# Scan stage of a state-space layer: time-major inputs moved off VectorE, C products in their place, and another place for the output accumulators in PSUM

## The diff under test

VectorE makes no time-major inputs behind those of turn 0. GpSimd makes the four tiles of state j = 0 for turns 1 and 2 and three of them from turn 3 on, where ScalarE makes the fourth. VectorE takes nine C products instead of six, and each comes directly behind its scan, where it came behind the next scan. The work that takes a PSUM pair is listed in one order (ITEMS), each item takes the pair that has been free longest, and the output accumulators take a pair ahead of step 26 and keep it: steps 26 to 31 share two pairs, and the projection of the first two channel tiles is put between their transposes. The late step sizes on GpSimd come one step earlier, and the turning of the late inputs (`turn`) is listed behind step 11, its copy on ScalarE behind step 13.

```diff
@@ -228,3 +228,2 @@
     BX_PAIRS = (4, 2, 6)
-    AHEAD = len(BX_PAIRS)
     LAG = 2
@@ -233,5 +232,4 @@
     YB = bank[0:2]
-    OUT_BANKS = (2, 3)
-    BY_VECTOR = (0, 7, 14, 21, NK - 3, NK - 1)
-    STEP_SIZES_AT, TURN_AT = 4, 10
+    BY_VECTOR = (0, 5, 9, 13, 17, 21, 25, NK - 3, NK - 1)
+    ITEMS = [*range(4), "delta", *range(4, 12), "turn", *range(12, 26), "out", *range(26, NK)]
     C_RING = 3
@@ -303,17 +301,11 @@
 
-        def bx_item(k):
-
-            return k + (k >= STEP_SIZES_AT) + (k >= TURN_AT)
-
-        def step_of(item):
-
-            if item in (STEP_SIZES_AT, TURN_AT + 1):
-                return None
-            return item - (item > STEP_SIZES_AT) - (item > TURN_AT + 1)
-
-        def item_bank(item):
-            return BX_PAIRS[item % AHEAD]
+        place, before, holds = {}, {}, list(zip(BX_PAIRS, [None] * len(BX_PAIRS)))
+        for item in ITEMS:
+            place[item], before[item] = holds.pop(0)
+            if item != "out":
+                holds.append((place[item], item))
+        OUT_BANKS = (place["out"], place["out"] + 1)
 
         def bx_bank(k):
-            return pair_bank(item_bank(bx_item(k)))
+            return pair_bank(place[k])
 
@@ -356,4 +348,5 @@
 
-        VECTOR_SHARE = [(0, 0), (0, 1)]
-        POOL_TILES = slice(2, ST)
+        def pool_tiles(n):
+            return slice(0 if n < 3 else 1, ST)
+
         SCALAR_SHARE = [(1, 0), (1, 1)], [(1, 2), (1, 3)]
@@ -427,3 +420,3 @@
                 sp.wait_ge(S["timed_pool"], NH - 1)
-                sp.wait_ge(S["timed_vector"], NH + 1)
+                sp.wait_ge(S["timed_vector"], GROUP)
                 sp.wait_ge(S["sum_done"], GROUP * NP + 2)
@@ -449,5 +442,5 @@
                         pool.wait_ge(S["bx_psum"], GROUP * (n - 1))
-                    nc.gpsimd.tensor_tensor(timed[:, n % 2, POOL_TILES, :, 0, :],
-                                            dx_time[:, n // NP, POOL_TILES, :].rearrange("p s (b d) -> p s b d", d=DB),
-                                            free_bcast(free_bcast(b_time[:, POOL_TILES, J * (n % NP)], 2, DB), 2,
+                    nc.gpsimd.tensor_tensor(timed[:, n % 2, pool_tiles(n), :, 0, :],
+                                            dx_time[:, n // NP, pool_tiles(n), :].rearrange("p s (b d) -> p s b d", d=DB),
+                                            free_bcast(free_bcast(b_time[:, pool_tiles(n), J * (n % NP)], 2, DB), 2,
                                                        GROUP * NB),
@@ -472,4 +465,4 @@
                             S["hc_pool"], 1)
-                    if k in (5, 6):
-                        late_step_size(k - 3)
+                    if k in (4, 5):
+                        late_step_size(k - 2)
                     if k % GROUP and (k + 5) // GROUP < NH:
@@ -559,3 +552,3 @@
                         act.wait_ge(S["bx_psum"], GROUP * (n - 1))
-                    time_inputs(scalar_times, n, VECTOR_SHARE[:n % 2 if part else 0] + SCALAR_SHARE[part]).then_inc(S["timed_scalar"], 1)
+                    time_inputs(scalar_times, n, SCALAR_SHARE[part] + [(0, 0)][:part if n > 2 else 0]).then_inc(S["timed_scalar"], 1)
 
@@ -576,9 +569,9 @@
                         for t in (2, 3):
-                            magnitude(t, bank[item_bank(STEP_SIZES_AT) + t - 2])
+                            magnitude(t, bank[place["delta"] + t - 2])
                     if k in (4, 5):
                         log_of_one_plus(k - 2)
-                    if k == TURN_AT + 1:
+                    if k == 13:
                         act.wait_ge(S["dx_time_psum"], 3)
                         nc.scalar.copy(dx_time[:, 1, :, :].rearrange("p s (q d) -> p q s d", q=GROUP),
-                                       pair_bank(item_bank(TURN_AT + 1)).rearrange("p q (s d) -> p q s d", s=ST)).then_inc(
+                                       pair_bank(place["turn"]).rearrange("p q (s d) -> p q s d", s=ST)).then_inc(
                             S["dx_time_late"], 1)
@@ -656,9 +649,2 @@
 
-                def late_inputs(n):
-                    if n == NP:
-                        dve.wait_ge(S["dx_time_late"], 1)
-                    if n >= 2:
-                        dve.wait_ge(S["bx_psum"], GROUP * (n - 1))
-                    time_inputs(vector_times, n, VECTOR_SHARE[n % 2:]).then_inc(S["timed_vector"], 1)
-
                 positive_part(0, bank[4])
@@ -675,3 +661,2 @@
                 first_inputs(1)
-                late_inputs(1)
 
@@ -695,12 +680,9 @@
                                                  0.0, ALU.mult, ALU.add).then_inc(S["scan_done"], 1)
-                    if k - 1 in BY_VECTOR:
-                        weigh(k - 1)
+                    if k in BY_VECTOR:
+                        weigh(k)
                     if k == 3:
                         for t in (2, 3):
-                            positive_part(t, bank[item_bank(STEP_SIZES_AT) + t - 2])
-                    if k % GROUP == 0 and 2 <= k // GROUP + 2 < NH:
-                        late_inputs(k // GROUP + 2)
+                            positive_part(t, bank[place["delta"] + t - 2])
                     if k in (GROUP * NP + 1, GROUP * NP + 2):
                         gate(k - GROUP * NP - 1)
-                weigh(NK - 1)
                 for t in range(2, DT):
@@ -778,3 +760,2 @@
                         pe.wait_ge(S["timed_pool"], n)
-                        pe.wait_ge(S["timed_vector"], n + 2)
                     for i in range(NB):
@@ -835,32 +816,34 @@
                 pe.wait_ge(S["dp_diag"], DT)
-                for item in range(AHEAD, NK + 2):
-                    read = step_of(item - AHEAD)
-                    if read is not None:
-                        wait_bank_read(pe, read)
-                    elif item - AHEAD == STEP_SIZES_AT:
+                summed = 0
+                ready_pieces = [(t, pair) for t in range(2) for pair in range(2)]
+                for item in ITEMS[len(BX_PAIRS):]:
+                    read = before[item]
+                    if read == "delta":
                         pe.wait_ge(S["abs_done"], DT)
                         pe.wait_ge(S["relu_done"], DT)
-                    else:
+                    elif read == "turn":
                         pe.wait_ge(S["dx_time_late"], 1)
-                    if item == STEP_SIZES_AT:
+                    else:
+                        wait_bank_read(pe, read)
+                    if item == "delta":
                         for t in (2, 3):
-                            project_delta(t, bank[item_bank(item) + t - 2])
-                    elif item == TURN_AT + 1:
+                            project_delta(t, bank[place[item] + t - 2])
+                    elif item == "turn":
                         for t in (2, 3):
-                            ins = turn_dx(t, bank[item_bank(item) + t - 2])
+                            ins = turn_dx(t, bank[place[item] + t - 2])
                         ins.then_inc(S["dx_time_psum"], 1)
+                    elif item == "out":
+                        pe.wait_ge(S["out_loaded"], 16)
+                        for st in range(2):
+                            nc.tensor.matmul(out_tile(st), ident[:, :], x[:, st, :], start=(st == 0), stop=False,
+                                             skip_group_check=True)
                     else:
-                        state_inputs(step_of(item))
-                    if read is not None and read >= LAG:
-                        state_sum(read - LAG)
-                state_sum(NK - 5)
-                pe.wait_ge(S["out_loaded"], 16)
-                wait_bank_read(pe, NK - 3)
-                for st in range(2):
-                    nc.tensor.matmul(out_tile(st), ident[:, :], x[:, st, :], start=(st == 0), stop=False,
-                                     skip_group_check=True)
-                for t in range(2):
-                    for pair in range(2):
-                        project_out(t, pair)
-                for k in range(NK - 4, NK):
+                        state_inputs(item)
+                        if item > ITEMS[ITEMS.index("out") - 1] and ready_pieces:
+                            project_out(*ready_pieces.pop(0))
+                    while isinstance(read, int) and summed <= read - LAG:
+                        state_sum(summed)
+                        summed += 1
+                assert not ready_pieces
+                for k in range(summed, NK):
                     state_sum(k)
@@ -869,3 +852,3 @@
                         project_out(t, pair)
-                warm_up(nc, bank[7], ident, 16)
+                warm_up(nc, bank[place[NK - 1]], ident, 16)
         m.end_phase()
```

More of the change, by code:

```diff
@@ L841, in _ @@
                         pe.wait_ge(S["abs_done"], DT)
                         pe.wait_ge(S["relu_done"], DT)
-                    else:
-                        pe.wait_ge(S["dx_time_late"], 1)
-                    if item == STEP_SIZES_AT:
+                    elif read == "turn":
```

(8 more changed lines are left out.)

## The computation

```python
def _L0_attn_a_ref(x, W_in, conv_w, conv_b, W_x, W_dt, b_dt, A_log, Dp, W_out):
    # 512 inner channels, 16 states; in front: projection, causal convolution, silu
    ...
    delta = jax.nn.softplus(delta @ W_dt.T + b_dt)
    A = -jnp.exp(A_log)
    deltaA = jnp.exp(delta[..., None] * A)
    BX = delta[..., None] * Bm[:, :, None, :] * xc[..., None]
    ...
    _, hs = jax.lax.associative_scan(combine, (deltaA, BX), axis=1)   # h[t] = deltaA[t] * h[t-1] + BX[t]
    y = jnp.einsum('bldn,bln->bld', hs, Cm) + Dp * xc
    out = y * jax.nn.silu(z) @ W_out.T
    return out
```

## Baseline

| | us |
|---|---|
| time, median of 3 runs (lowest, highest) | 611.05 (609.62, 612.47) |
| the profiled execution's own time | 609.31 |
| its span, slowest core; all cores | 607.6; 592.1 to 607.6 |
| VectorE busy over the span | 212.3 (35%) |
| ScalarE busy | 174.2 (29%) |
| GpSimd busy | 137.7 (23%) |
| TensorE matmul busy | 480.8 (79%) |
| DMA of expert weights on the chain that ended last | 12% of the span |

### Profiler output for the unedited kernel

The page is one execution under the profiler, slowest core; times in us unless marked ns, Lnnn a source line. Parts: engine busy times, 40 slices in busy tenths (PEclk is TensorE's granted clock), DMA queues, the critical chain, the costliest instruction groups (busy, mean ns, idle before and its releaser), DMA issues. The chain is left out here.

```text
span 607.6 us, 10853 instructions; the slowest of 8 cores (592.1 to 607.6 us)
## 1 busy us (share of the span) xinstructions
PE 480.8 (79%) x4719; PEld 260.0 (43%) x4719; DVE 212.3 (35%) x342; ACT 174.2 (29%) x321; POOL 137.7 (23%) x160
## 2 busy tenths in 40 slices
PE   7987967989999977565999995865779997454697
PEld 6434434434673422121445573764556432111253
DVE  2559879899430000000006749411252000000000
ACT  1566947768021000000013577010121101000010
POOL 0005588679010000000006515700000100000000
PEclk8885767778889997777799996798799999776799
DMA  6860982515779999999962030199809999999993
GB/s 156 286 179 2 271 282 70 174 36 180 270 239 283 322 343 341 340 344 325 340 182 71 6 70 2 48 314 321 292 6 320 274 341 342 334 331 339 342 349 117
DMA packets 37008, 139.46 MB, mean 230 GB/s; under 512 B 10944, under 2 KB 13568, under 8 KB 22880
## 3 DMA queue, kind: packets, MB, share of 16 engines
q1 hardware_dynamic: 36960, 138.76, 70.3%
HBM read 136.59 MB, written 1.11 MB: 227 GB/s over the span
## 5 line engine op out<-in xcount | busy, mean ns | idle before, releaser
L1115 PE MATMUL psum<-expert_slot,moe_merged 128*1 128x512 f32 x512 | 67.7, 676 | 34.0 <-DMA expert_slot<-in_w 34.0
L169 PE MATMUL psum<-ident 128*128 128x128 f32 x459 | 72.5, 310 | 9.5 <-PEq L63 4.4
L984 ACT ACTIVATE moe_xln_then_hidden<-psum 128x1024 f32<-128x1024 f32 x16 | 16.4, 1025 | 215.2 <-PE psum L1115 198.9
L1160 PE MATMUL psum<-expert_slot,moe_hidden_t 128*1 128x256 f32 x768 | 58.5, 426 | 15.9 <-DMA expert_slot<-in_w 15.3
L169 PEld LDWEIGHTS psum<-ident 128*128 128x128 f32 x459 | 58.9, 159 | 17.1 <-issue 11.9
L694 DVE TENSOR_TENSOR_SCAN ring<-ring,psum 128x1024 f32<-128x1024 f32 x26 | 58.5, 2268 | 5.4 <-PE psum L782 4.0
L782 PE MATMUL psum<-ident,expert_slot 128*128 128x128 f32 x256 | 45.0, 336 | 12.7 <-DVE ring L687 7.9
L782 PEld LDWEIGHTS psum<-ident,expert_slot 128*128 128x128 f32 x256 | 36.1, 170 | 43.6 <-issue 26.9
L1034 DVE COPY moe_hidden_t<-psum 128x32 f32<-128x32 f32 x16 | 3.1, 192 | 146.0 <-PE psum L1142 146.0
L1115 PEld LDWEIGHTS psum<-expert_slot,moe_merged 128*1 128x1 f32 x512 | 13.0, 90 | 80.1 <-issue 78.9
L1039 DVE COPY moe_route_t_then_o<-psum 128x256 f32<-128x256 f32 x16 | 6.8, 425 | 113.7 <-PE psum L1160 113.7
(11 more groups left out here) (258 smaller groups left out, 611.8 us busy)
## 6 DMA issues: line engine op xcount, KB each, us to landing
expert_slot<-in_w SPq DMA_DIRECT2D x47, 2048.0 KB, 28.6
moe_expert_slot<-in_w SPq DMA_DIRECT2D x8, 2048.0 KB, 26.0
expert_slot<-in_w SPq DMA_DIRECT2D x24, 512.0 KB, 13.4
c_rep<-bc_scratch SPq DMA_DIRECT2D x12, 128.0 KB, 4.4
expert_slot<-bc_scratch SPq DMA_DIRECT2D x10, 128.0 KB, 4.4
dbc_then_c_rep<-bc_scratch SPq DMA_DIRECT2D x10, 128.0 KB, 3.1
ring<-in_W_inT SPq DMA_DIRECT2D x2, 512.0 KB, 8.0
expert_slot<-expert_slot SPq DMA_DIRECT2D x8, 128.0 KB, 3.7
```

What stands on the lines that cost most here:

```text
L169: nc.tensor.transpose(bank[:, 0:P], ident[:, :], ident[:, :])
L984: nc.scalar.activation(hid[:, :], pair, ACT.Gelu).then_inc(S["gelu"], 1)
L1115: ins = nc.tensor.matmul(h_banks[c][j * EQ:j * EQ + 1, :], merged[:, t, e:e + 1], weights.expert(layer, n, 0, j)[:, t, c * BANK:(c + 1) * ...
L1160: ins = nc.tensor.matmul(bank[6][j * EQ:j * EQ + 1, 0:D], hid_t[:, k, j:j + 1], weights.expert(layer, n, 1, j)[:, k, :], start=(k == 0), s ...
```

## A guess before measuring

The prediction took VectorE to set the scan stage's pace, with TensorE and GpSimd taking over after the change. From 611 us it took 16 us of VectorE relief and added 6 us given back: 601 us, range 593 to 609.

## On the chip

Change in run time: -3.3%.

| | before | after |
|---|---|---|
| time, median (lowest, highest), us | 610.34 (607.34, 612.47) | 589.58 (588.88, 592.16) |
| ratio, 95% interval | | 0.967 (0.962 to 0.972) |
| span of the slowest core; all cores, us | 607.6; 592.1 to 607.6 | 587.2; 569.3 to 587.2 |

The account below looks back on a forecast made before the run.

Parts of the forecast that it names:

- VectorE sets the pace, and about 16 us of its work go: Scan stage: VectorE busy 33.3 of 35 us; 19.4 us of late inputs go, 3.6 us of C products come.
- the 19.4 us of the sum: VectorE's input line in the scan stage: about 19.4 of its 24.4 us go with the late inputs.
- the two groups of eight that stay: VectorE's inputs of the first turn in the scan stage: two groups at about 2.5 us each remain.
- TensorE and GpSimd take over and give back 6 of the 16 us: Scan stage: TensorE and GpSimd, nearly full, become the pace and return some 6 of 16 us relief.
- The output products between the last steps bring little gain or loss: Steps 26 to 31, with two PSUM pairs left: moving 4.4 us of output products there changes little.
- What the stage loses leaves the total: Mixture of experts starts behind the scan, streaming weights to its end: each us the scan stage loses leaves the total.
- The rival, 615 us by waits of 2 us in each of the last six scans: Last six scans wait some 2 us each, GpSimd falls behind, relief is eaten: 615 us; chance of slower 0.07.

## Afterwards

### Why the prediction was wrong

The prediction said 601 us, 593 to 609; the kernel took 589.6, twice the forecast gain. Main cause of the measured outcome: VectorE's late inputs (the time-major inputs behind those of turn 0) are gone and each of its C products stands directly behind its scan, and the two need each other. With everything of the change but that order, the kernel took 608.5 us where the kernel before took 610.7 (0.994); the order put alone into the kernel before took it to 0.985, on another chip; both together, 0.967. On the mean of the cores the gain was 20.4 us, 10.4 more than the 10 of the forecast: 3.9 us of that in the stage from the first to the last scan, 5.2 in the tail behind it, 1.3 in the rest.

**VectorE sets the pace, and about 16 us of its work go.** Right. Between the first and the last scan VectorE lost 19.0 us of input tiles and gained 3.6 us of products and 1.4 us in the scans, and the stage fell from 105.8 to 91.9 us, 13.9 us. That VectorE's input line lost just the 19.4 us of the sum, from 24.4 to 5.0, is in part luck: the two groups of eight that stay, taken at 2.5 us each, took 1.66 and 2.44 us, and in the change, beside GpSimd's longer input instruction, 1.66 and 3.30 us.

**TensorE and GpSimd take over and give back 6 of the 16 us.** This step failed: VectorE's idle time in the stage was 8.0 us before and 8.2 us after, so on balance nothing was given back; what the 16 us lost on the way to 13.9 was mostly the 1.4 us of scans. VectorE's waits for TensorE did not grow, they fell from 6.3 to 3.7 us, and 2.8 us of waits for transfers came in their place. The prediction added up how much work each engine had, and gave the place of a C product in VectorE's queue no term. A step that VectorE multiplies holds its PSUM pair until the product is read; behind the next scan, that is one scan of 2.3 us longer, and TensorE, which works in order, holds its sums and the next transposes back meanwhile. With the products put back behind the next scan, and the work of every engine the same, VectorE stood idle for 22.6 us and the stage took 106.1 us. So a loss of the kind that the prediction feared exists, 14.4 us of idle time and not 6; it comes with the order, and the change had put the order right. Put alone into the kernel before, the new order was worth 9.5 of 605.0 us, a gain for which the sum had no term.

It also took TensorE's load at the clock of the kernel before. That clock rose, from 0.76 to 0.83 between the first and the last scan (means over the cores): TensorE was at a granted clock of 0.50 there for 29.4 us before, for 8.1 us in the change, and for 23.4 us with the products behind the next scan. On the other chip it was 17.1 us with the order alone, and 33.4 us in the kernel before with its late inputs in another form. How much of the loss by the late products is the stops and how much the lower clock behind them was not separated. The clock alone does not make the gain: core 0 of the kernel before, at 0.87 over the stage, took 104.1 us for it, and core 0 of the change, at 0.80, took 90.1.

TensorE did come close: on the slowest core it was busy for all of the 35 us from 110 to 145 us, where it had 31.7 before, and three scans waited about 1.1 us each for it there; on core 3, at a granted clock of 0.98, VectorE waited for TensorE 0.5 us in the whole stage. GpSimd stands as close: with three products moved back to it, the ratio was 0.973, and TensorE waited 7.4 us for GpSimd's input tiles on the slowest core.

**The output products between the last steps bring little gain or loss.** The time bears this out: with the accumulators behind the scans again, the ratio was 0.969 (0.965 to 0.973, on the second chip), beside 0.967 (0.965 to 0.969, on the first). But the sum had no term for the tail, and the tail fell from 15.7 to 10.5 us, 5.2 us of the gain that the forecast lacked. Two parts of the change shorten it. TensorE's last stretch starts behind the product of step 29, which now comes one scan earlier: with the order alone the tail was 11.0 us, where the kernel before with its late inputs in another form, equal to it in time, had 13.7 on the same chip. And the half of the projection that moved ahead is no longer in it: with the late products and the early accumulators the tail was 11.3 us. Having one, the other adds little: what early accumulators save in the tail, the last scans pay at least in part in waits (0.97, 1.18 and 1.18 us on the slowest core).

**What the stage loses leaves the total.** Right: the expert layer started 18.5 us earlier on the mean of the cores and its own length changed by 1.4 us. That and the 0.9 us of the delta-rule layer were not followed further.

**The rival, 615 us by waits of 2 us in each of the last six scans.** It did not come: three scans waited about 1.1 us each. A stall through TensorE's order, of the kind that it named, is what the late products make.

**What lost a little.** VectorE waited for rows of C in the change, 4.7 us on the slowest core and 1.0 to 5.2 us on six others, none on core 0; on the slowest core of the kernel before it waited for no transfer in the stage. SyncE, slowest core of the change:

```profile
57.48 0.59 SPq L151 DMA_DIRECT2D expert_slot<-in_w  x1
...
59.86 0.67 SPq L151 DMA_DIRECT2D expert_slot<-in_w  x1
62.52 1.09 SPq L380 DMA_DIRECT2D expert_slot<-bc_scratch  x2
```

The rows for turn 4 are issued at 62.52 us behind two loads of 2 MB, the last of them lands at 80.44 us, and the product that needs them starts at 80.53 us. On the slowest core of the kernel before they land at 82.33 us, and no product waited for them; a faster stage reaches that product sooner. That another order of these loads would save the wait was not tried.

### What to carry to other kernels

Price an instruction on a shared buffer by two numbers: its own duration, and how long its place in the queue keeps the buffer from the engine that needs it next. Where the consumer works in order, the second can be the larger: here a place one scan later cost 14.4 us of idle time, as much as all that moving the work had won (14.0 us). When a change moves work and reorders it at once, run each half alone; here they gave 0.994 and, on another chip, 0.985, and 0.967 together.

### What the runs showed of the hardware

VectorE's small tiles were mostly waiting. One of 128x256 took 952 ns on average in the kernel before; two took 0.59 us together while GpSimd was idle or at the end of an instruction (at 49.38 us on the slowest core), and two took 3.61 us beside GpSimd. VectorE and GpSimd of the kernel before there:

```profile
49.38 0.59 DVE L352 TENSOR_SCALAR expert_slot<-expert_slot,b_time 128x256 f32<-128x256 f32 x2
...
65.17 3.61 DVE L352 TENSOR_SCALAR expert_slot<-expert_slot,b_time 128x256 f32<-128x256 f32 x2 [0.94 <-PE psum L782]
...
48.48 1.04 POOL L450 TENSOR_TENSOR expert_slot<-expert_slot,b_time 128x512 f32<-128x512 f32 x1 [2.73 <-PE psum L782]
...
65.21 1.04 POOL L450 TENSOR_TENSOR expert_slot<-expert_slot,b_time 128x512 f32<-128x512 f32 x1 [3.93 <-PE psum L782]
66.21 2.41 POOL L470 TENSOR_TENSOR ring<-ring,dbc_then_c_rep 128x1024 f32<-128x1024 f32 x1
```

The tiles at 65.17 us end at 68.78 us, 0.16 us behind GpSimd's two instructions. On all cores of the kernel before, 151 of the 176 late tiles end 0.15 to 0.19 us behind the end of a GpSimd instruction, and the other 25 took 0.32 to 0.35 us. So some 0.6 us of the 952 ns of a mean tile was waiting, by the difference to these 25. In another form, with two SBUF tensors as inputs, a tile took 927 ns on the slowest core, and GpSimd's input instruction 1166 ns in the place of 1067. The scans beside them, with one input in SBUF and one in PSUM, kept their mean of 2.27 us. The Trainium skill, "SBUF — State Buffer", section "SBUF: two separate sides", says that VectorE and GpSimd share a pair of SBUF ports under an exclusive lock: a VectorE instruction in a two-port mode, or one with two SBUF inputs beside a GpSimd instruction that reads SBUF, and the GpSimd instruction shut each other out for the whole instruction. These traces agree with it: both forms were slow, the tiles end where GpSimd's instructions end, and the scans took no notice. No run here shows the lock itself, or in which mode the one-input form ran.

The order of VectorE alone shortened this waiting as well: in the kernel before with its products right behind their scans, the late tiles between the first and the last scan took 15.1 us, where in the run with the two-input form on that chip they took 17.3 us. A busy time that holds such waits is no fixed cost.

TensorE's granted clock fell behind a long stop. With the products put back behind the next scan, slowest core, ahead of a stop of 4.11 us and behind it (stretch and its length in us; busy us of TensorE, its weight loads, VectorE, ScalarE and GpSimd; granted clock; DMA share and GB/s):

```profile
98.00:104.00 6.00, 5.98 (x28) 2.51 (x28) 2.75 (x2) 5.74 (x14) 6.00 (x4) 0.81 0.30 68
108.00:110.00 2.00, 1.92 (x10) 1.59 (x10) 0.03 (x1) 0.00 (x0) 1.76 (x1) 0.50 0.57 234
```

The granted clock was 0.50 from 107.2 to 114.0 us and 0.81 again behind that, and four matmuls of a sum took 1.98 us at 109.98 us where they took 1.28 us at 102.70 us. The upper level was not the same everywhere either: on the second chip every core of every run stood at 0.50 or 1.00 in the stage, on the first most stood at 0.50 or 0.81 and some at 1.00.
